# Fused adaLN and routed attention: other slot orders, spread statistics, a second bank for the last P^T

## The diff under test

The slot lists are split: the first 18 slots use one list on each engine (SyncE keeps its one list), the others another. The statistics of the first norm for batches 4 to 15, until now four batches in one slot, are taken one batch a slot. The dummy transposes in front of some early TensorE stages go from 8 to 4 (and a third `h_transpose` gets them). In the last heavy batch P^T alternates between banks 4 and 1, and VectorE copies bank 1 out. The scatter moves from lag 19 to 17, behind the fourth normalisation. Lists of ScalarE and TensorE are left out below; the other lists are whole. `A_AT` has the same values as before.

```diff
-A_AT = [5 * b // 2 for b in range(B)]
+A_AT = [0, 2, 5, 7, 10, 12, 15, 17, 20, 22, 25, 27, 30, 32, 35, 37]
 SCORES_AT = A_AT[-1] + 12
 H0 = SCORES_AT + 29
 L0 = H0 - 4 * B
 END = H0 + 4 * B + 16
-
-
-def run_slots(stages):
+HEAD = 18
+
+
+def run_slots(head, stages=None):
 
     for t in range(END):
-        for phase, lag, f, *unit in stages:
+        for phase, lag, f, *unit in head if t < HEAD or stages is None else stages:
...
-        STATS_AT = (4, 11, 19)
+        STATS_AT = (3, 13, 22)
...
+        LAST_PT_BANKS = (4, 1)
...
             def late_rstd(t):
-                if t - 1 in STATS_AT:
-                    rstd1(2 + STATS_AT.index(t - 1))
+                if t - 4 in STATS_AT:
+                    rstd1(2 + STATS_AT.index(t - 4))
...
-            run_slots([("T", 0, gather_first), ("A", 7, residual), ("L", 4, normalise, 0), ("H", 9, normalise_h, 3),
-                       ("H", 6, normalise_h, 0), ("H", 6, normalise_h, 1), ("L", 6, normalise, 3), ("T", 0, late_rstd),
-                       ("A", 9, modulate), ("A", 10, rms), ("L", 4, normalise, 1), ("H", 6, normalise_h, 2),
-                       ("H", 1, gather), ("A", 11, xhat), ("A", 7, ln2_rstd), ("H", 19, scatter), ("L", 15, add_light),
-                       ("L", 4, normalise, 2)])
+            run_slots([("L", 4, normalise, 1), ("A", 7, residual), ("H", 9, normalise_h, 3), ("H", 6, normalise_h, 0),
+                       ("T", 0, gather_first), ("L", 4, normalise, 2), ("H", 6, normalise_h, 1), ("A", 9, modulate),
+                       ("A", 11, xhat), ("H", 6, normalise_h, 2), ("T", 0, late_rstd), ("A", 7, ln2_rstd),
+                       ("L", 6, normalise, 3), ("H", 1, gather), ("L", 15, add_light), ("H", 17, scatter),
+                       ("L", 3, normalise, 0), ("A", 10, rms)],
+                      [("A", 7, residual), ("H", 9, normalise_h, 3), ("H", 6, normalise_h, 0), ("T", 0, late_rstd),
+                       ("H", 6, normalise_h, 1), ("L", 6, normalise, 3), ("A", 9, modulate), ("L", 15, add_light),
+                       ("H", 6, normalise_h, 2), ("T", 0, gather_first), ("H", 1, gather), ("H", 17, scatter),
+                       ("A", 10, rms), ("L", 4, normalise, 1), ("A", 7, ln2_rstd), ("A", 11, xhat),
+                       ("L", 3, normalise, 0), ("L", 4, normalise, 2)])
...
             def pt_evac_h(b, u):
                 g = 4 * b + u
+                if b == B - 1 and u % 2:
+                    return
                 act.wait_ge(hv["PTp"], g + 1)
                 if g == 0:
                     act.wait_ge(lt["Op"], 2 * B)
                 at_least(act, hv["Op"], b)
                 act.activation(pt[u][:, :], ps[4][:, :], ACT.Copy).then_inc(hv["PT"], 1)
...
             def h_transpose(b):
-                if b in (0, 2):
-                    keep_busy(8)
+                if b in (0, 2, 4):
+                    keep_busy(4)
...
             def scores_a(b):
                 k = b % 2
                 if b < 3:
-                    keep_busy(8)
+                    keep_busy(4)
                 pe.wait_ge(a["qkT"], 2 * b + 2)
...
                 if g == 0:
                     pe.wait_ge(lt["oTd"], B)
-                at_least(pe, hv["PT"], g)
+                bank = 4
+                if b == B - 1:
+                    bank = LAST_PT_BANKS[u % 2]
+                    if u % 2:
+                        pe.wait_ge(hv["xq"], B)
+                        at_least(pe, hv["PTd"], u // 2)
+                    else:
+                        pe.wait_ge(hv["PT"], 4 * b + u // 2)
+                else:
+                    at_least(pe, hv["PT"], g)
                 for i in range(4):
-                    mm = pe.transpose(ps[4][:, i * P:(i + 1) * P], pr[u][:, i * P:(i + 1) * P], ident[:, :])
+                    mm = pe.transpose(ps[bank][:, i * P:(i + 1) * P], pr[u][:, i * P:(i + 1) * P], ident[:, :])
                 mm.then_inc(hv["PTp"], 1)
...
-                    pe.wait_ge(hv["PT"], 4 * b + 2 * n + 2)
+                    if b == B - 1:
+                        pe.wait_ge(hv["PT"], 4 * b + n + 1)
+                        pe.wait_ge(hv["PTd"], n + 1)
+                    else:
+                        pe.wait_ge(hv["PT"], 4 * b + 2 * n + 2)
...
-            def stats1(i):
-
-                dve.wait_ge(x_in[i], 16)
-                for b in range(4 * i, 4 * i + 4):
+            def stats1(lo, hi):
+
+                dve.wait_ge(x_in[lo // 4], 16)
+                for b in range(lo, hi):
                     for q in range(C):
                         dve.bn_stats(st1[:, b, q, :], X[:, b, q, :]).then_inc(st1_done, 1)
...
             def late_stats(t):
-                if t in STATS_AT:
-                    stats1(1 + STATS_AT.index(t))
-                    mean_var1(1 + STATS_AT.index(t))
+                for n, first in enumerate(STATS_AT):
+                    if first <= t < first + 4:
+                        b = 4 * (n + 1) + t - first
+                        stats1(b, b + 1)
+                    if t == first + 3:
+                        mean_var1(n + 1)
 
             def late_mean(t):
-                if t - 2 in STATS_AT:
-                    neg_mean_rstd(2 + STATS_AT.index(t - 2))
+                if t - 5 in STATS_AT:
+                    neg_mean_rstd(2 + STATS_AT.index(t - 5))
...
+            def pt_evac_last(b, u):
+                if b == B - 1:
+                    dve.wait_ge(hv["PTp"], 4 * b + u + 1)
+                    dve.wait_ge(hv["Op"], b)
+                    dve.tensor_copy(pt[u][:, :], ps[LAST_PT_BANKS[1]][:, :]).then_inc(hv["PTd"], 1)
+
...
+            def recip_late(b):
+                if b < B - 1:
+                    recip_h(b, 3)
+
+            def recip_last(b):
+                if b == B - 1:
+                    recip_h(b, 3)
...
-            run_slots([("A", 10, neg_mean_rstd2), ("L", 6, recip, 2), ("A", 12, keep_scores), ("T", 0, weights),
-                       ("H", 4, k_evac_h), ("L", 5, neg_max, 2), ("A", 14, xt_lo), ("L", 12, finish_light),
-                       ("A", 5, v_evac), ("A", 4, mask_max), ("H", 5, recip_h, 0), ("H", 4, neg_max_h, 0),
-                       ("L", 6, neg_max, 3), ("H", 5, neg_max_h, 3), ("H", 6, recip_h, 1), ("L", 9, o_evac_l),
-                       ("H", 4, neg_max_h, 1), ("L", 2, q_evac_l), ("T", 0, select_1), ("L", 7, recip, 3),
-                       ("L", 4, neg_max, 0), ("L", 7, pt_evac, 2), ("H", 7, recip_h, 3), ("T", 0, late_stats),
-                       ("L", 3, k_evac_l), ("A", 8, ln2_stats), ("H", 12, finish_heavy), ("L", 5, recip, 1),
-                       ("L", 5, v_evac_l), ("H", 6, recip_h, 2), ("L", 6, pt_evac, 1), ("L", 5, pt_evac, 0),
-                       ("H", 4, neg_max_h, 2), ("L", 8, pt_evac, 3), ("H", 6, v_evac_h), ("T", 0, select_2),
-                       ("L", 4, neg_max, 1), ("H", 10, o_evac_h), ("A", 7, attn_out), ("A", 11, route),
-                       ("T", 0, select_3), ("A", 5, recip_a), ("L", 4, recip, 0), ("T", 0, late_mean),
-                       ("A", 8, aggregate)])
+            run_slots([("L", 5, v_evac_l), ("T", 0, select_3), ("H", 7, pt_evac_last, 1), ("A", 10, neg_mean_rstd2),
+                       ("H", 8, pt_evac_last, 3), ("H", 4, k_evac_h), ("L", 6, recip, 2), ("L", 12, finish_light),
+                       ("A", 14, xt_lo), ("L", 7, recip, 3), ("A", 5, v_evac), ("H", 5, recip_h, 0), ("L", 9, o_evac_l),
+                       ("H", 4, neg_max_h, 0), ("T", 0, weights), ("L", 2, q_evac_l), ("A", 4, mask_max),
+                       ("H", 5, neg_max_h, 3), ("L", 4, neg_max, 0), ("L", 6, neg_max, 3), ("T", 0, late_stats),
+                       ("A", 8, ln2_stats), ("L", 8, pt_evac, 3), ("H", 6, recip_h, 1), ("L", 4, neg_max, 1),
+                       ("L", 4, recip, 0), ("L", 5, neg_max, 2), ("H", 4, neg_max_h, 1), ("A", 11, route),
+                       ("L", 5, pt_evac, 0), ("H", 7, recip_late), ("A", 5, recip_a), ("H", 12, finish_heavy),
+                       ("H", 6, recip_h, 2), ("H", 4, neg_max_h, 2), ("A", 12, keep_scores), ("T", 0, select_2),
+                       ("H", 6, v_evac_h), ("T", 0, late_mean), ("H", 6, recip_last), ("L", 7, pt_evac, 2),
+                       ("L", 5, recip, 1), ("L", 6, pt_evac, 1), ("H", 10, o_evac_h), ("A", 8, aggregate),
+                       ("L", 3, k_evac_l), ("T", 0, select_1), ("A", 7, attn_out)],
+                      [("A", 10, neg_mean_rstd2), ("H", 7, pt_evac_last, 1), ("A", 12, keep_scores),
+                       ("L", 5, neg_max, 2), ("H", 8, pt_evac_last, 3), ("A", 14, xt_lo), ("H", 4, k_evac_h),
+                       ("L", 12, finish_light), ("H", 5, recip_h, 0), ("H", 4, neg_max_h, 0), ("L", 6, recip, 2),
+                       ("A", 4, mask_max), ("A", 5, v_evac), ("L", 6, neg_max, 3), ("H", 5, neg_max_h, 3),
+                       ("L", 9, o_evac_l), ("T", 0, late_stats), ("L", 2, q_evac_l), ("H", 6, recip_h, 1),
```

(45 more changed lines are left out.)

## The computation

```python
h = _layernorm(x) * (1 + ca) + sa
x = x + ga * attn(h, W, b)                 # one head, causal, per batch
h = _layernorm(x) * (1 + cb) + sb
light = light_local_attn(h, ...)           # windows of 128, 8 heads
scores_q, idx_q = route(h, q_token, 128)   # 50 rounds of coordinate descent, then top_k
scores_kv, idx_kv = route(h, kv_token, 256)
heavy = scatter(idx_q, heavy_attn(h[idx_q], h[idx_kv], scores_kv, ...) * scores_q)
x = x + gb * (light + heavy)
```

## Where the time went without the edit

| | before |
|---|---|
| median of 3 runs | 482.2 us |
| profiled execution, its own time | 482.58 us |
| its span | 480.7 us |
| TensorE matmuls busy | 445.8 us (93%) |
| TensorE weight loads | 393.3 us (82%) |
| VectorE | 328.1 us (68%) |
| ScalarE | 345.6 us (72%) |
| GpSimd | 267.3 us (56%) |
| granted TensorE clock, mean | 0.986 |

### One profiled run, no edit

One profiled execution on the slowest core, in us unless ns is written; L12 is line 12 of the kernel. 1 busy time (PEld: TensorE's weight loads), 2 busy tenths in 40 slices (PEclk: granted clock), 3 DMA queues, 4 the chain that ended last, 5 costly groups with the idle time before them and its releaser, 6 DMA issues.

```text
span 480.7 us, 12054 instructions
## 1 busy us (share of the span) xinstructions
PE 445.8 (93%) x4088; PEld 393.3 (82%) x4088; DVE 328.1 (68%) x1099; ACT 345.6 (72%) x1260; POOL 267.3 (56%) x325
## 2 busy tenths in 40 slices
PE   7858889999999999899997799999999999999994
PEld 6747688998989988787786688888888888888873
DVE  5874788778768897989879964555555454555551
ACT  3665989889788877677775678667776766677761
POOL 3147576576576776332332335544666666556555
PEclk9996999999999999999999999999999999999998
DMA  6880000001001001000000000100000010000002
GB/s 219 237 314 22 14 13 13 13 1 33 25 1 35 23 20 49 3 12 13 12 12 13 6 8 24 35 18 7 12 11 13 12 18 14 16 12 13 7 8 22
DMA packets 20108, 16.28 MB, mean 34 GB/s; under 512 B 1968, under 2 KB 18880, under 8 KB 19792
## 3 DMA queue, kind: packets, MB, share of 16 engines
q1 hardware_dynamic: 16480, 13.01, 8.8%
q0 software_dynamic: 2816, 2.10, 3.3%
q10 hardware_dynamic: 752, 0.40, 0.3%
HBM read 10.23 MB, written 5.28 MB: 32 GB/s over the span
## 4 chain that ended last, share of the span: by engine, by line
PE 64%; DVE 14%; ACT 5%; issue 4%; POOL 4%; POOLq 0%; ACTq 0%; DVEq 0%
PE bank L905 6%; PE bank L916 6%; PE bank L660 6%; PE bank L931 6%; PE bank L662 5%; PE bank L661 5%; PE bank L813 4%; PE bank L854 4%; PE bank L843 4%; PE bank L827 4%; ACT pr L591 3%; PE bank L872 3%; DVE cd_min L1208 3%; PE bank L944 3%; DVE nmx L1162 2%
## 5 line engine op out<-in xcount | busy, mean ns | idle before, releaser
L420 POOL TENSOR_TENSOR pr<-pr,rinv 128x512 f32<-128x512 f32 x64 | 66.5, 1040 | 84.2 <-DVE rinv L1168 84.2
L432 POOL TENSOR_TENSOR pr<-pr,rinv 128x512 f32<-128x512 f32 x64 | 72.7, 1155 | 63.8 <-DVE rinv L1313 63.8
L591 ACT ACTIVATE pr<-bank,nmx 128x128 f32<-128x128 f32 x256 | 90.5, 377 | 20.8 <-DVE nmx L1162 20.7
L634 ACT ACTIVATE pr<-bank,nmx 128x256 f32<-128x256 f32 x128 | 59.3, 485 | 19.3 <-DVE nmx L1307 19.3
L1307 DVE TENSOR_REDUCE nmx<-bank 128x2 f32<-128x512 f32 x64 | 41.9, 681 | 33.4 <-PE bank L905 33.4
L644 ACT ACTIVATE pt<-bank 128x512 f32<-128x512 f32 x64 | 38.2, 596 | 27.0 <-PE bank L916 27.0
L591 ACT ACTIVATION_READ_ACCUMULATOR pr<-bank,nmx 128x1 f32 x256 | 55.5, 217 | 0.0
L1162 DVE TENSOR_REDUCE nmx<-bank 128x4 f32<-128x512 f32 x64 | 42.8, 672 | 8.5 <-PE bank L813 8.4
L827 PE MATMUL bank<-ident,pr 128*128 128x128 f32 x256 | 38.9, 275 | 7.4 <-POOL pr L420 6.8
L916 PE MATMUL bank<-ident,pr 128*128 128x128 f32 x256 | 38.8, 274 | 1.6 <-ACT pt L644 1.6
L827 PEld LDWEIGHTS bank<-ident,pr 128*128 128x128 f32 x256 | 29.6, 141 | 10.6 <-POOL pr L420 8.5
(11 more groups left out here) (218 smaller groups left out, 1315.8 us busy)
## 6 DMA issues: line engine op xcount, KB each, us to landing
mod_bc<-mod_rows_scratch SPq DMA_DIRECT2D x1, 2560.0 KB, 15.4
X<-in_L_attn_x SPq DMA_DIRECT2D x4, 512.0 KB, 8.0
xh_scratch<-xhs SPq DMA_DIRECT2D x16, 128.0 KB, 1.9
out<-X SPq DMA_DIRECT2D x16, 128.0 KB, 1.8
mod_bc<-mod_rows_scratch SPq DMA_DIRECT2D x1, 1024.0 KB, 7.8
wkv_raw<-in_L_ffn_wkv_light SPq DMA_DIRECT2D x1, 512.0 KB, 7.6
mod_bc<-mod_rows_scratch SPq DMA_DIRECT2D x1, 512.0 KB, 3.8
wmod_sb<-in_L_wmod ACTq DMA_DIRECT2D x1, 384.0 KB, 5.3
```

Of the source, the lines that this page charges most:

```text
L420: pool.tensor_tensor(q, q, rinv[u][:, :, None].broadcast_to([P, 4, P]), ALU.mult)\
L432: pool.tensor_tensor(q, q, rinv[u][:, 0:2, None].broadcast_to([P, 2, N]), ALU.mult)\
L591: act.activation(pr[u][:, i * P:(i + 1) * P], ps[bank][:, i * P:(i + 1) * P], ACT.Exp, bias=nmx[u][:, i:i + 1], accum_out=sums[u][:, i:i + ...
L634: act.activation(pr[u][:, i * N:(i + 1) * N], ps[bank][:, i * N:(i + 1) * N], ACT.Exp, bias=nmx[u][:, i:i + 1], accum_out=sums[u][:, i:i + ...
```

## Forecast, written ahead of the run

TensorE was taken to bound the kernel for most of the span, with time to win only at the two ends. Head 5.5 us and end about 2 us, 7.5 us off 482.2, gave 474.7 us, range 468.5 to 480.5 us.

## Measured

Faster: a run takes 0.7% less time than it did.

The changed kernel takes 478.8 us (median of 20 runs, 476.65 to 483.11) against 482.48 us before (20 runs beside it): ratio 0.993, 95% interval 0.9913 to 0.9948. Timed again, it took 479.19 us, ratio 0.9927 (0.9903 to 0.9952). The change makes the kernel faster by 3.4 to 3.7 us; 7.5 us were forecast.

What follows compares the result with a forecast made beforehand.

Steps and rivals of the forecast that it cites:

- the head: Start of the kernel, up to the first light scores: 5.5 us won, and all later slots follow in order.
- the end: Last heavy batch: two banks for P^T and the scatter behind the fourth normalisation bring the last result about 2 us earlier.
- the middle: Light phase: nothing counted for the new orders, error of some us either way; heavy phase: TensorE full, nothing to win.
- spreading the statistics: Head: one batch a slot, behind the values' copy, removes VectorE's 1.64 us block; about 2.5 of TensorE's 4.00 us wait back.
- The head's clock: TensorE from 36 to 48 us, at 0.65 of full clock: about 3 us back from work at low clock.
- The rival: Light phase: new orders cost 0.7 us in each of 16 batches, 11 us against 7.5 won: 486 us; chance of slower 0.07.
- the 16 missing dummies: Early TensorE stages: leaving out 16 dummy transposes costs little, since they stand where TensorE waits.

## Review

### Why the prediction had the direction right and the size wrong

The forecast was 7.5 us of gain: 5.5 us from the head (the part up to the first light scores), 2 us from the end, nothing from the middle. The median moved by 3.7 us.

**Main cause of the gain.** The head, shortened by spread statistics and new lists together: in the profiles the first light scores start at 49.2 us instead of 53.5 us, and this lead of 4.3 us reaches the last heavy scores (4.4 us). The end adds 1.4 us. That makes the 5.8 us between the two profiles. The other 2.1 us down to the gain of the medians lie between this execution of the changed kernel (476.66 us) and its median (478.8 us).

**The step that failed: spreading the statistics was taken for what shortens the head.** The forecast said that one batch a slot takes the block of 1.64 us away and gives back 2.5 of the 4.00 us that TensorE waits for VectorE, and with it work at low clock. The wait did shrink by 2.5 us: with the spread alone in the kernel before, it fell to 1.50 us. But the kernel became slower, 484.07 us (ratio 1.0044, 1.0024 to 1.0064). TensorE then waited 1.67 us for ScalarE's copy of K^T and 0.60 us for GpSimd, its clock still fell, to 0.72 between 36 and 48 us, and the first light scores started at 53.8 us. The rest of the change without the spread is no better: the changed kernel with the statistics in blocks took 483.88 us (1.0038, 1.0022 to 1.0054). There GpSimd works the reciprocal roots of the last four batches, one operation of 1.64 us, right ahead of a normalisation, and TensorE waits 2.52 us for that instead of 1.18 us. Counted from the first transpose of a normalised input to the first light scores, the head took 43.3 us with the spread alone, 41.2 us with all but the spread, 39.0 to 39.3 us with both, and 41.1 and 43.4 us with neither. So only both together gain: the new lists are orders for the new slots of the statistics and of their roots. Both runs moved the roots on GpSimd along with the statistics on VectorE; the two were not separated.

**The head's clock was priced from one execution: the term that was mis-sized.** The forecast added 3 us for work at low clock, from one stretch at 0.65 of full between 36 and 48 us. In another execution with the same head the stretch had 0.91, and from the first transpose to the first light scores the head took 41.1 us, not 43.4 us. The changed head takes 39.0 to 39.3 us. So the head gains 1.8 to 4.4 us, according to the execution of before with which it is compared, and not 5.5 us. Which of the two is the more frequent was not counted; the mean clock over the execution with the deep fall, 0.986, is also the kernel's usual one. Filling the 4.00 us stall of the kernel before with 24 dummy transposes raised its mean clock from 0.986 to 0.989 and moved its time by nothing that can be measured (ratio 1.0001, 0.9975 to 1.0027). The stretch had 0.86 in the profile of that run, so what a full clock there would be worth is not shown.

**The end was put at 2 us: measured 1.4 us.** From the last heavy scores to the end it is 17.9 us before and 16.5 us after. Before, two things held the transposes of the last batch's fourth P^T group, which began at 470.71 us: the fourth normalisation, behind the scatter on GpSimd, ended at 470.50 us, and the one bank came free at 470.56 us, when ScalarE's third copy ended. The change takes both away. By these times either part alone would have left the other in its place and gained next to nothing; neither was run by itself. After the change these transposes begin at 464.81 us, some 0.5 us behind both gates (464.26 and 464.31 us), since TensorE then works eight output products of the batch before (1.06 us from 463.92 us); by these times that is most of the missing 0.6 us.

**The middle was counted as zero: right at equal clock, not in every execution.** From the first light to the last heavy scores it is 409.3 us before and 409.2 us after. The rival, that the new light orders cost 0.7 us a batch, did not come. But the granted clock falls there in some executions, behind waits of 1.7 to 1.9 us for GpSimd in the selection; with two stretches of 0.79 the same kernel took 411.3 us over this part, so 2.1 us of the gain are lost there. The kernel before has two such waits, ending at 202.67 and 259.26 us, the changed kernel three, ending at 198.53, 254.83 and 270.21 us. Twelve dummy transposes in front of two of them gave 477.88 us and 481.64 us, about 1 and 0.6 us below the two kernels without them, which the intervals do not separate.

The Trainium skill, page "TensorE: Matmul & The Clock Gate", section "Part 1: The HAM clock gate", says of the warm-up at a kernel's start that the point of the change of clock varies from run to run. These traces show the like for falls late in a kernel: the changed kernel, profiled twice with nothing edited, has full clock throughout the selection once, and two stretches at 0.79 the other time.

**That the 16 missing dummies cost little: right.** Put back, the changed kernel took 479.6 us (ratio 0.9937 against 0.993).

What stays open: how the rest divides over single executions. Head and end give 3.2 to 5.8 us in the profiles, and the medians 3.7 us; how often the clock falls in the head and in the selection of each kernel was not counted.

### What to carry to other kernels

A lead that is computed from a stall holds only if the next wait on the batch's way from engine to engine is shorter too: follow the batch through the other engines' lists before the stall's length is put into the sum. The same at a place with two gates, as the bank and the scatter at the end: note when each opens before one of them is given the price. Where the granted clock of a profile falls below full, look at it in a second execution before it is priced; here one stretch had 0.65 and 0.91. Order and granularity of small work on engines that go through their lists in order are to be changed together, and tried together: the spread alone cost 1.8 us, the rest of the change without it 1.6 us, and both gained 3.7 us.

### What the runs showed of the hardware

Twenty executions of the changed kernel spread over 6.5 us (476.65 to 483.11 us), and the span goes with TensorE's mean granted clock: 474.8 us at 0.996, 478.3 us at 0.986, 481.3 us at 0.981. But more clock is not always less time: of the six executions with more dummies in the head's waits, the longest (476.9 us) had the highest clock, 0.999.

A stretch at low clock can follow a short wait: 0.79 from 256 to 264 us behind a wait of 1.71 us, in a part where TensorE was busy for 5.32 of the 8 us before. The same wait was there in the other profile of this kernel (1.72 us), and the clock stayed full.

GpSimd takes 1.64 us for the reciprocal roots of 128x8 numbers and some 0.7 us for 128x2.
